# Attention's y: two f32r parts for its centring and turning, the second output half ahead of it, and a later place for the weight split

## The chip, the cores and the metric

One Trainium2 chip with eight cores. The kernel runs as one program on all eight: each of four batch rows lies on two cores, each of which hands back one half of the row's tokens. The time is that of the slowest core, in device microseconds.

## The reference, cut to what matters

The model is two layers of retention (attention without a softmax) with a feed-forward stage, then a quantized cross product and a last feed-forward stage. The change touches retention alone (and the names of four signals in the last stage):

```
for i in range(L):                                  # L = 2
    xn = layer_norm(x, ln_gamma, ln_beta)
    ret = msr(xn, Wq[i], Wk[i], Wv[i], Wg[i], Wo[i], gn_gamma[i], gn_beta[i], D) + x
    ...
def msr(x, Wq, Wk, Wv, Wg, Wo, gg, gb, D):          # 8 heads of 64
    q, k, v = ...                                   # x @ Wq, x @ Wk, x @ Wv
    scores = jnp.einsum('bnhd,bmhd->bhnm', q, k) * D
    y = jnp.einsum('bhnm,bmhd->bnhd', scores, v)
    y = group_norm(y, gg, gb)                       # per head: (y - mean) * rsqrt(var + eps)
    return silu(x @ Wg) * y @ Wo
```

## The kernel before, in words

Nearly every product is made of three f32r products: each operand is kept as a high part (rounded to f32r) and a low part (what the rounding left), and the function split_product adds high x high, high x low and low x high in PSUM (lines 210, 211, 212). A high part is made on ScalarE or GpSimd, a low part on VectorE (the helper low, line 1138) or GpSimd.

A layer's retention is eight items, numbered 0 to 7. An item is a chunk c of 128 columns (two heads) and a half h of the 512 tokens; their order is (0,0) (1,0) (0,1) (1,1) (2,0) (3,0) (2,1) (3,1). The two layers run the same items; n counts them through both. The order of work is written out by hand for each engine in its own function attn_item. On TensorE an item n has, in this order:

- kv_rows: the rows of k and v (with the turning of an earlier y inside, line 472);
- role: the query's columns; then values(n-1), which gives y of the item before in bank 4 (lines 440 to 450; ahead of role in items 6 and 7); then key_turn (line 391);
- the first half of the output products of item n-2 (attn_out, lines 210 to 212 with w_out); sum_turn(n-1), which multiplies y of item n-1 by a matrix that subtracts the mean over the head, and turns it at the same time (line 463); the second half of the output products;
- scores(n) (line 420), in items of h = 0 the key's state (line 407), then gate_role(n).

In items 1 and 7 eight transposes of the normed rows stand next to sum_turn (ln_turn, line 343).

y's way, engine by engine: ScalarE copies bank 4 to y_parts (y_copy, line 919); TensorE's sum_turn; ScalarE squares (y_square, line 925); VectorE sums the squares (y_sum, lines 1259 and 1261); GpSimd raises to the power -1/2 (line 1715); VectorE scales (y_scale, line 1267); TensorE turns it back in the next item (line 472). In the same time the scores are masked on VectorE (mask_scores, line 1292, twice), ScalarE makes their high parts (diag_hi, line 980), and VectorE and GpSimd make one low part each (lines 1138 and 1753).

The input weights of a chunk (w_in: q, k, v and gate columns) are loaded whole and split in two halves: GpSimd does the first, ScalarE (high) and VectorE (low) the second. SPLIT_IN_AT says in which item a chunk is split: chunk 2 in item 3, chunk 3 in item 4; items 4 and 5 are the first to use them, and kv_rows waits there for both halves:

```
            def weights_in(g):
                pe.wait_ge(s["wa_lo_rest"], g + 1)
                pe.wait_ge(s["wa_lo_first"], g + 1)
...
                elif h == 0:
                    weights_in(g)
```

wa_lo_rest is counted up by VectorE's part of the split, which stands behind the low part of the query in attn_item. SyncE's queue holds the loads in the order of the chunks; each load of a weight buffer waits for the low parts of the chunk that lay in it before.

Of the kernel before, what the change touches and what calls it, by code (L numbers as in the profile page):

```python
# [5 lines left out]
P = 128  # L6
# [55 lines left out]
y_copied y_squared y_summed y_eps y_pow y_normed y_affine y_gated gated_hi gated_low a_added  # L62
# [9 lines left out]
r_hi r_low r_logits r_copied r_top r_gap r_exp r_den r_rden r_w2 r_comb  # L72
# [3 lines left out]
def decoder_kernel(nc, x, wa_attn, wb_attn, wa_ffn, wb_ffn, params, b2, consts, decay,  # L76
# [6 lines left out]
    with ExitStack() as ctx:  # L83
# [25 lines left out]
        yT = sb("y_parts", [P, 2, HALF], f32)  # L109
# [10 lines left out]
        centre = sb("centre_stacked", [P, HEAD], f32)  # L120
# [206 lines left out]
        def _(pe):  # L327
# [66 lines left out]
            def key_state(n):  # L394


                if n:
                    pe.wait_ge(s["y_copied"], n)
# [26 lines left out]
            def values(n):  # L425
# [7 lines left out]
                if h == 0:  # L433
                    pe.wait_ge(s["st_sum"], first_half_index(n) + 1)
                else:
                    pe.wait_ge(s["y_copied"], n)
# [16 lines left out]
            def sum_turn(n):  # L453

                pe.wait_ge(s["y_copied"], n + 1)
                if n and n % NI < NI - 1:
                    pe.wait_ge(s["gated_low"], n)
                elif n == 0:
                    pe.wait_ge(s["centre_set"], 1)
                for t in range(HT):  # L460
                    for r in range(2):
                        at_ = (t * 2 + r) * HEAD
                        mm = pe.matmul(y_bank(n)[:, at_:at_ + HEAD], yT[:, r, t * P:(t + 1) * P], centre[:, :], start=True, stop=True)  # L463
                mm.then_inc(s["a_summed"], 1)
# [26 lines left out]
            def attn_item(l, i):  # L491
# [31 lines left out]
                if 2 <= i < NI - 2:  # L523
                    attn_out(n - 2, (0,))
                if i >= 1:
                    sum_turn(n - 1)
                if 2 <= i < NI - 1:
                    attn_out(n - 2, (1,) if i < NI - 2 else range(HT))
# [9 lines left out]
                scores(n)  # L538
                if i:
# [321 lines left out]
        def _(act):  # L861
# [55 lines left out]
            def y_copy(n):  # L917
                act.wait_ge(s["a_values"], n + 1)
                act.activation(yT[:, :, :].rearrange("p r n -> p (r n)"), bank[4][:, :], ACT.Copy).then_inc(s["y_copied"], 1)
# [12 lines left out]
            def attn_item(l, i):  # L932
# [57 lines left out]
                if i >= 2:  # L990
                    y_square(n - 1)
# [7 lines left out]
                if i == NI - 1:  # L999
                    diag_hi(1)  # L1000
                    ln_affine(2 * l + 1, 0, ATTN_LN_BANKS, (2, 3))
                if i:
# [126 lines left out]
        def _(dve):  # L1129
# [124 lines left out]

            def y_sum(n):
# [54 lines left out]
            def attn_item(l, i):  # L1310
# [23 lines left out]
                if i == NI - 2:  # L1334
                    split_out(chunk_of(2 * l, SPLIT_OUT_ATTN[i]))
                dve.wait_ge(s["q_hi"], n + 1)
                low(qT[:, n % 2, 1, :], bank[1][:, 0:HALF], qT[:, n % 2, 0, :]).then_inc(s["q_low"], 1)
                if i in SPLIT_IN_AT and i < NI - 1 and i:
                    split_in(chunk_of(2 * l, SPLIT_IN_AT[i]))
                dve.wait_ge(s["k_hi"], n + 1)  # L1340
                low(kT[:, n % 2, 1, :], bank[0][:, 0:HALF], kT[:, n % 2, 0, :]).then_inc(s["k_low"], 1)
                if n == 1:
# [35 lines left out]
                low(S_diag[:, 0, 1, :], bank[2][:, 0:SCORED], S_diag[:, 0, 0, :]).then_inc(s["diag_low"], 1)  # L1378
                if i == NI - 1:
                    ln_low(2 * l + 1, 0, 0)  # L1380
                    ln_split(2 * l + 1, 0, (2,))
                    y_sum(n - 1)
                    y_scale(n - 1)
# [253 lines left out]
            def combine():  # L1637
                dve.wait_ge(s["r_exp"], 1)
                dve.tensor_scalar(rt[:, 2, :], rt[:, 1, :], 1.0, None, ALU.add).then_inc(s["r_den"], 1)
                dve.wait_ge(s["r_den"], 1)  # L1640
                dve.reciprocal(rt[:, 3, :], rt[:, 2, :]).then_inc(s["r_rden"], 1)
                dve.wait_ge(s["r_rden"], 1)
                dve.tensor_tensor(rt[:, 4, :], rt[:, 1, :], rt[:, 3, :], ALU.mult).then_inc(s["r_w2"], 1)
                dve.wait_ge(s["r_w2"], 1)
                dve.tensor_tensor(rt[:, 5, :], rt[:, 3, :], rt[:, 4, :], ALU.add).then_inc(s["r_comb"], 1)
                dve.wait_ge(s["r_comb"], 1)
# [276 lines left out]
```

## Time and profile before

| | |
|---|---|
| time, median of 3 runs | 515.62 us (515.42 to 567.93) |
| the profiled execution | 515.13 us |
| its span, slowest core | 513.3 us (512.2 to 513.3 over the cores) |
| TensorE busy | 496.0 us, 97% |
| VectorE busy | 354.6 us, 69% |
| ScalarE busy | 209.0 us, 41% |
| GpSimd busy | 240.7 us, 47% |
| chain that ended last | TensorE 77%, VectorE 8%, issue 6%, GpSimd 5% |

The span is from the first to the last instruction of a core; the time has 1.8 us around it. Ends of products are modelled, so that their durations overlap: the pace of a row of products is read from their starts. PE is TensorE, PEld its weight loads, DVE VectorE, ACT ScalarE, POOL GpSimd. Item 3 of the first layer runs on TensorE from about 45.0 to 55.9 us, item 4 to 67.3 us.

### The profile page before, as it was taken

To read this page: it belongs to the slowest core of one execution; us is meant where nothing else is said; L and a number is where in the kernel's file an instruction comes from. 1 tells how busy PE (TensorE), PEld (TensorE's weight loads), DVE (VectorE), ACT (ScalarE), POOL (GpSimd) and SP (SyncE) were. 2 spreads that over 40 slices of the span, in tenths; PEclk is the share of its full clock that TensorE was granted. 3 is DMA by queue.
4 is the path that set the end of the run, shared out by engine and by line. 5 is a ranking of instruction groups with operands and counts; after the bars stand their busy time and mean duration, and the time that the engine had idled before them with its cause. 6 is when DMAs were issued, how large, how long until landed. Compare 5 with 4: busy or idle time off the path is not lost.

```text
span 513.3 us, 8796 instructions; the slowest of 8 cores (512.2 to 513.3 us)
## 1 busy us (share of the span) xinstructions
PE 496.0 (97%) x3506; PEld 436.4 (85%) x3506; DVE 354.6 (69%) x579; ACT 209.0 (41%) x396; POOL 240.7 (47%) x177
## 2 busy tenths in 40 slices
PE   7899999999999999999999999999998989999997
PEld 3799999997999998999999888999985446999996
DVE  5886667778575183866676776387597984788883
ACT  3355545573243223454554643144331631343220
POOL 1345732772563254237527733632564502664751
PEclk9999999999999999999999999999999999999999
DMA  8605205415224011033025583223024000164721
GB/s 229 210 2 123 83 1 155 137 40 164 84 83 110 13 35 48 1 106 102 2 75 172 155 266 115 82 72 94 1 84 123 1 1 1 52 197 123 214 74 41
DMA packets 10616, 47.07 MB, mean 92 GB/s; under 512 B 1744, under 2 KB 2128, under 8 KB 6352
## 3 DMA queue, kind: packets, MB, share of 16 engines
q1 hardware_dynamic: 10288, 46.42, 29.8%
q8 instruction: 28, 0.46, 0.4%
q10 hardware_dynamic: 288, 0.09, 0.1%
q14 instruction: 12, 0.10, 0.1%
HBM read 45.99 MB, written 0.52 MB: 91 GB/s over the span
## 4 chain that ended last, share of the span: by engine, by line
PE 77%; DVE 8%; issue 6%; POOL 5%; ACT 2%; DMA 1%; SPq 0%; POOLq 0%; DVEq 0%
PE bank L210 22%; PE bank L212 21%; PE bank L211 21%; PE bank L420 2%; PE bank L463 2%; POOL ffn_hidden L1711 2%; DMA raw_in<-wa_attn_dram 1%; PE bank L447 1%; PE bank L407 1%; DVE ffn_hidden L1138 1%; POOL y_rstd L1715 1%; DVE w_in L1138 1%; PE bank L343 1%; DVE x_turned L1138 1%; PE bank L472 1%
## 5 line engine op out<-in xcount | busy, mean ns | idle before, releaser
L210 PE MATMUL bank<-x_turned,w_in 128*128 128x256 f32 x528 | 152.4, 289 | 1.9 <-DVE x_turned L1138 1.0
L212 PE MATMUL bank<-x_turned,w_in 128*128 128x256 f32 x528 | 149.3, 283 | 0.0
L211 PE MATMUL bank<-x_turned,w_in 128*128 128x256 f32 x528 | 149.3, 283 | 0.0
L210 PEld LDWEIGHTS bank<-x_turned,w_in 128*128 128x128 f32 x528 | 100.9, 191 | 7.2 <-issue 3.0
L1711 POOL TENSOR_TENSOR ffn_hidden<-hidden,one 128x512 fp32r<-128x512 f32 x41 | 51.5, 1259 | 108.5 <-ACT hidden L1023 70.6
L211 PEld LDWEIGHTS bank<-x_turned,w_in 128*128 128x128 f32 x528 | 101.0, 191 | 0.4
L212 PEld LDWEIGHTS bank<-x_turned,w_in 128*128 128x128 f32 x528 | 101.0, 191 | 0.0
L1138 DVE TENSOR_TENSOR ffn_hidden<-hidden,ffn_hidden 128x512 fp32r<-128x512 f32 x41 | 56.7, 1392 | 49.9 <-POOL ffn_hidden L1711 49.9
L210 PE MATMUL bank<-w_out,ffn_hidden 128*128 128x512 f32 x164 | 64.7, 395 | 0.0
L211 PE MATMUL bank<-w_out,ffn_hidden 128*128 128x512 f32 x164 | 64.1, 391 | 0.0
L212 PE MATMUL bank<-w_out,ffn_hidden 128*128 128x512 f32 x164 | 63.9, 389 | 0.0
L1743 POOL TENSOR_TENSOR w_in<-raw_in,w_in 128x1024 fp32r<-128x1024 f32 x23 | 59.8, 2600 | 1.5
L1023 ACT ACTIVATE hidden<-bank,params 128x256 f32<-128x256 f32 x64 | 30.2, 474 | 69.6 <-PE bank L212 69.4
L1138 DVE TENSOR_TENSOR w_in<-raw_in,w_in 128x1024 fp32r<-128x1024 f32 x24 | 46.6, 1943 | 3.0 <-ACT w_in L871 1.7
L1711 POOL TENSOR_TENSOR w_in<-raw_in,one 128x1024 fp32r<-128x1024 f32 x23 | 44.4, 1930 | 7.0 <-PE bank L212 4.8
L210 PE MATMUL bank<-w_in,x_turned 128*128 128x256 f32 x128 | 37.3, 291 | 2.8 <-DVE w_in L1138 1.4
L887 ACT ACTIVATE w_out<-raw_out 128x1024 fp32r<-128x1024 f32 (+2 forms) x25 | 29.9, 1197 | 23.6 <-PE bank L212 23.6
L1138 DVE TENSOR_TENSOR w_out<-raw_out,w_out 128x1024 fp32r<-128x1024 f32 (+2 forms) x27 | 36.4, 1353 | 2.1 <-ACT w_out L887 1.7
L212 PEld LDWEIGHTS bank<-w_out,ffn_hidden 128*128 128x128 f32 x164 | 30.8, 188 | 6.6
L212 PE MATMUL bank<-w_in,x_turned 128*128 128x256 f32 x128 | 36.2, 283 | 0.0
L211 PE MATMUL bank<-w_in,x_turned 128*128 128x256 f32 x128 | 36.2, 283 | 0.0
L210 PEld LDWEIGHTS bank<-w_out,ffn_hidden 128*128 128x128 f32 x164 | 30.9, 188 | 6.0 <-issue 0.4
(236 smaller groups left out, 907.7 us busy)
## 6 DMA issues: line engine op xcount, KB each, us to landing
raw_in<-wa_mlp_dram SPq DMA_DIRECT2D x9, 1024.0 KB, 7.5
raw_in<-wa_ffn_dram SPq DMA_DIRECT2D x8, 1024.0 KB, 9.5
raw_out<-wb_ffn_dram SPq DMA_DIRECT2D x8, 1024.0 KB, 7.2
raw_in<-wa_attn_dram SPq DMA_DIRECT2D x7, 1024.0 KB, 6.9
raw_out<-wb_mlp_dram SPq DMA_DIRECT2D x9, 512.0 KB, 4.6
raw_out<-wb_attn_dram SPq DMA_DIRECT2D x8, 256.0 KB, 2.8
raw_in<-wa_attn_dram SPq DMA_DIRECT2D x2, 512.0 KB, 8.0
quant_area_attn<-quant_w_dram SPq DMA_DIRECT2D x1, 1024.0 KB, 6.5
```

What stands on the lines that cost most here:

```text
L210: pe.matmul(out_, wh, vh, start=start, stop=False)
L211: pe.matmul(out_, wh, vl, start=False, stop=False)
L212: return pe.matmul(out_, wl, vh, start=False, stop=stop)
L343: mm = pe.transpose(bank[banks[k // 2]][:, at_ + t * P:at_ + (t + 1) * P], xn[:, t, k * P:(k + 1) * P], ident[:, :])
L407: mm = pe.matmul(bank[4][:, 0:4 * HEAD], kR[:, part, t, :], v, start=(t, part) == (0, 0), stop=(t, part) == (HT - 1, 1))
L420: mm = pe.matmul(bank[2 + r][:, j * HALF:HALF + j * P], kT[rows, n % 2, kp, keys], qT[rows, n % 2, qp, rest], start=(kp, qp) == (0, 0), st ...
L463: mm = pe.matmul(y_bank(n)[:, at_:at_ + HEAD], yT[:, r, t * P:(t + 1) * P], centre[:, :], start=True, stop=True)
L887: act.activation(WB[:, g % 2, 0, 0:n], rawB[:, g % 2, 0:n], ACT.Copy).then_inc(s["wb_hi"], 1)
L1023: act.activation(hid[:, ft, :], bank[ft][:, 0:HALF], ACT.Gelu_apprx_tanh, bias=b1[:, l * CHUNKS + c, ft:ft + 1]).then_inc(s["f_gelu"], 1)
L1138: return dve.tensor_tensor(dst, full, f(hi), ALU.subtract)
L1711: return pool.tensor_tensor(hi, full, one[:, 0:1].to_broadcast([P, n]), ALU.mult)
L1743: pool.tensor_tensor(WA[:, g % 2, 1, 0:WSPLIT], rawA[:, g % 2, 0:WSPLIT], f(WA[:, g % 2, 0, 0:WSPLIT]), ALU.subtract).then_inc(s["wa_lo_fi ...
```

## The change

y goes to its sums as two f32r parts. ScalarE's copy of bank 4 writes the high part (signal y_hi in place of y_copied), and VectorE writes the low part from bank 4 and the high part (y_low). The centring matrix is f32r, and sum_turn makes two f32r products, one per part, where it made one in f32. What waited until y was copied out of bank 4 now waits for y_low.

On TensorE, in items 2 to 5, both halves of the output products go ahead of sum_turn. In item 7 sum_turn(n-1) goes behind ln_turn and scores; ScalarE's y_square goes behind the second ln_affine there.

On VectorE y_low(n-1) stands between the low parts of the query and of the key in items 1 to 5, ahead of the output weights' split in item 6, behind the key's low part in item 7; y_low of item 7 itself stands between y_sum and y_scale of item 6. Its part of the input weights' split moves, in items 3 and 4, from behind the query's low part to behind the low part of the first masked scores.

The four signals of the router's weights become one that is counted up four times.

```diff
@@ -106,7 +106,7 @@
         vdec = sb("v_decayed_rows", [P, HT, 2, HEAD], f32)
-        yT = sb("y_parts", [P, 2, HALF], f32)
+        yT = sb("y_parts", [P, 2, 2, HALF], f32r)
         sg = sb("gate_silu", [P, 2, HALF], f32)
@@ -117,7 +117,7 @@
         ident2 = sb("ident_stacked", [P, HEAD], f32)
-        centre = sb("centre_stacked", [P, HEAD], f32)
+        centre = sb("centre_stacked", [P, HEAD], f32r)
         mask = sb("causal", [P, SCORED], f32)
@@ -395,7 +395,7 @@
                 if n:
-                    pe.wait_ge(s["y_copied"], n)
+                    pe.wait_ge(s["y_low"], n)
                 if n % NI == 0:
@@ -433,7 +433,7 @@
                 else:
-                    pe.wait_ge(s["y_copied"], n)
+                    pe.wait_ge(s["y_low"], n)
                 for r in range(2):
@@ -452,7 +452,8 @@
-                pe.wait_ge(s["y_copied"], n + 1)
+                pe.wait_ge(s["y_hi"], n + 1)
+                pe.wait_ge(s["y_low"], n + 1)
                 if n and n % NI < NI - 1:
@@ -460,7 +461,9 @@
                         at_ = (t * 2 + r) * HEAD
-                        mm = pe.matmul(y_bank(n)[:, at_:at_ + HEAD], yT[:, r, t * P:(t + 1) * P], centre[:, :], start=True, stop=True)
+                        for part in range(2):
+                            mm = pe.matmul(y_bank(n)[:, at_:at_ + HEAD], yT[:, part, r, t * P:(t + 1) * P], centre[:, :],
+                                           start=part == 0, stop=part == 1)
                 mm.then_inc(s["a_summed"], 1)
@@ -521,11 +524,11 @@
                     ln_turn(2 * l, 1, ATTN_LN_BANKS)
                 if 2 <= i < NI - 2:
-                    attn_out(n - 2, (0,))
-                if i >= 1:
+                    attn_out(n - 2)
+                if 1 <= i < NI - 1:
                     sum_turn(n - 1)
-                if 2 <= i < NI - 1:
-                    attn_out(n - 2, (1,) if i < NI - 2 else range(HT))
+                if i == NI - 2:
+                    attn_out(n - 2)
                 if n:
                     pe.wait_ge(s["masked"], 2 * n)
@@ -536,6 +539,8 @@
                     ln_turn(2 * l + 1, 0, ATTN_LN_BANKS)
                 scores(n)
+                if i == NI - 1:
+                    sum_turn(n - 1)
                 if i:
                     if h == 0:
@@ -916,7 +921,7 @@
                 act.wait_ge(s["a_values"], n + 1)
-                act.activation(yT[:, :, :].rearrange("p r n -> p (r n)"), bank[4][:, :], ACT.Copy).then_inc(s["y_copied"], 1)
+                act.activation(yT[:, 0, :, :].rearrange("p r n -> p (r n)"), bank[4][:, :], ACT.Copy).then_inc(s["y_hi"], 1)
@@ -987,7 +992,7 @@
                 if i == 0:
                     gate_silu()
-                if i >= 2:
+                if 2 <= i < NI - 1:
                     y_square(n - 1)
                 if i == NI - 1:
@@ -999,6 +1004,7 @@
                     diag_hi(1)
                     ln_affine(2 * l + 1, 0, ATTN_LN_BANKS, (2, 3))
+                    y_square(n - 1)
                 if i:
                     gate_silu()
@@ -1252,6 +1258,11 @@
+            def y_low(n):
+                dve.wait_ge(s["y_hi"], n + 1)
+                low(yT[:, 1, :, :].rearrange("p r n -> p (r n)"), bank[4][:, :],
+                    yT[:, 0, :, :].rearrange("p r n -> p (r n)")).then_inc(s["y_low"], 1)
+
             def y_sum(n):
@@ -1332,13 +1343,16 @@
                     ln_rows(2 * l + 1, 0)
                 if i == NI - 2:
+                    y_low(n - 1)
                     split_out(chunk_of(2 * l, SPLIT_OUT_ATTN[i]))
                 dve.wait_ge(s["q_hi"], n + 1)
                 low(qT[:, n % 2, 1, :], bank[1][:, 0:HALF], qT[:, n % 2, 0, :]).then_inc(s["q_low"], 1)
-                if i in SPLIT_IN_AT and i < NI - 1 and i:
-                    split_in(chunk_of(2 * l, SPLIT_IN_AT[i]))
+                if 1 <= i < NI - 2:
+                    y_low(n - 1)
                 dve.wait_ge(s["k_hi"], n + 1)
                 low(kT[:, n % 2, 1, :], bank[0][:, 0:HALF], kT[:, n % 2, 0, :]).then_inc(s["k_low"], 1)
+                if i == NI - 1:
+                    y_low(n - 1)
                 if n == 1:
                     state_low(0)
@@ -1376,10 +1390,13 @@
                 dve.wait_ge(s["diag_hi"], 2 * n + 1)
                 low(S_diag[:, 0, 1, :], bank[2][:, 0:SCORED], S_diag[:, 0, 0, :]).then_inc(s["diag_low"], 1)
+                if i in SPLIT_IN_AT and 0 < i < NI - 1:
+                    split_in(chunk_of(2 * l, SPLIT_IN_AT[i]))
                 if i == NI - 1:
                     ln_low(2 * l + 1, 0, 0)
                     ln_split(2 * l + 1, 0, (2,))
                     y_sum(n - 1)
+                    y_low(n)
                     y_scale(n - 1)
                 if n and h == 0:
@@ -1636,14 +1653,14 @@
-                dve.tensor_scalar(rt[:, 2, :], rt[:, 1, :], 1.0, None, ALU.add).then_inc(s["r_den"], 1)
-                dve.wait_ge(s["r_den"], 1)
+                dve.tensor_scalar(rt[:, 2, :], rt[:, 1, :], 1.0, None, ALU.add).then_inc(s["r_weights"], 1)
+                dve.wait_ge(s["r_weights"], 1)
...
```

## Rows read from the trace of the kernel before

**Rows 1.** Busy us of each engine in item 4, granted clock (PEclk).

```profile
55.93:67.26 11.33, 11.33 (x96) 10.63 (x95) 6.66 (x15) 5.57 (x13) 8.62 (x6) 1.00 0.15 54
```

**Rows 2.** Order of time, item 3, TensorE: start, duration, engine, line.

```profile
51.41 0.39 PE L211 MATMUL bank<-w_out,y_gated_parts 128*128 128x512 f32 x1
...
51.87 1.01 PE L463 MATMUL bank<-centre_stacked,y_parts 128*128 128x64 f32 x8
...
52.70 0.48 PE L210 MATMUL bank<-w_out,y_gated_parts 128*128 128x512 f32 x1
...
53.24 0.40 PE L212 MATMUL bank<-w_out,y_gated_parts 128*128 128x512 f32 x1
...
53.57 0.91 PE L420 MATMUL bank<-attn_work 64*128 64x256 f32 x12
...
55.93 0.28 PE L210 MATMUL bank<-w_in,x_turned 128*128 128x256 f32 x1
```

**Rows 3.** Order of time, item 3, the other engines.

```profile
50.61 1.97 DVE L1138 TENSOR_TENSOR w_in<-raw_in,w_in 128x1024 fp32r<-128x1024 f32 x1
...
51.13 0.60 ACT L919 ACTIVATE y_parts<-bank 128x512 f32<-128x512 f32 x1 [0.58 <-PE bank L447]
...
54.11 1.01 POOL L1715 TENSOR_TENSOR y_rstd<-y_var_eps,minus_half 128x4 f32<-128x4 f32 x1 [0.94 <-DVE y_var_eps L1261]
...
55.50 0.55 DVE L1292 TENSOR_TENSOR masked_scores<-bank,causal 128x384 f32<-128x384 f32 x1
...
55.96 0.55 DVE L1138 TENSOR_TENSOR attn_work<-bank,attn_work 128x384 fp32r<-128x384 f32 x1
```

**Rows 4.** Order of time, item 4.

```profile
62.73 1.01 PE L463 MATMUL bank<-centre_stacked,y_parts 128*128 128x64 f32 x8
...
64.19 0.42 DVE L1259 TENSOR_REDUCE y_square_sums<-y_squares 128x4 f32<-128x256 f32 x1 [0.44 <-ACT y_squares L925]
...
64.42 0.91 PE L420 MATMUL bank<-attn_work 64*128 64x256 f32 x12
...
64.89 1.01 POOL L1715 TENSOR_TENSOR y_rstd<-y_var_eps,minus_half 128x4 f32<-128x4 f32 x1 [0.19 <-DVE y_var_eps L1261]
...
67.26 0.28 PE L210 MATMUL bank<-w_in,x_turned 128*128 128x256 f32 x1
```

**Rows 5.** VectorE's weight split with GpSimd idle, from a feed-forward item.

```profile
151.36 1.23 DVE L1138 TENSOR_TENSOR w_in<-raw_in,w_in 128x1024 fp32r<-128x1024 f32 x1
```

**Rows 6.** GpSimd in items 3 and 4: the weight split, the second scores.

```profile
49.10 2.39 POOL L1743 TENSOR_TENSOR w_in<-raw_in,w_in 128x1024 fp32r<-128x1024 f32 x1
...
57.00 1.01 POOL L1753 TENSOR_TENSOR attn_work<-masked_scores,attn_work 128x384 fp32r<-128x384 f32 x1 [1.88 <-ACT attn_work L980]
```

**Rows 7.** Weight loads by form: busy us, mean ns of one, idle before.

```profile
L463 PEld LDWEIGHTS bank<-centre_stacked,y_parts 128*128 128x128 f32 x128 | 15.5, 191 | 1.5 <-ACT y_parts L919 1.5
...
L447 PEld LDWEIGHTS bank<-attn_work 128*128 128x128 f32 x64 | 11.4, 189 | 0.9 <-DVE attn_work L1138 0.6
...
L692 PEld LDWEIGHTS bank<-ident_bf,quant_area_h 128*128 128x128 bf16 x16 | 1.0, 97 | 2.1 <-POOL quant_area_h L1837 1.2 <-ACT quant_area_attn L1061 0.6
```

**Rows 8.** Order of time, item 2's y: an f32r product of 128 columns and the next.

```profile
50.13 0.27 PE L447 MATMUL bank<-attn_work 128*128 128x128 f32 x1
50.24 0.33 PE L440 MATMUL bank<-attn_work 128*128 128x256 f32 x1
```

**Rows 9.** Order of time, item 1: y's copy and its sums.

```profile
29.37 0.58 ACT L919 ACTIVATE y_parts<-bank 128x512 f32<-128x512 f32 x1
...
30.05 1.06 PE L463 MATMUL bank<-centre_stacked,y_parts 128*128 128x64 f32 x8
```

**Rows 10.** TensorE's first products.

```profile
1.46 6.59 PE L823 MATMUL bank<-warm 128*128 128x512 bf16 x16 [1.46 <-DVE warm L1130]
```

**Rows 11.** TensorE's last product.

```profile
509.65 0.39 PE L212 MATMUL bank<-w_out,ffn_hidden 128*128 128x512 f32 x1
```

**Rows 12.** Granted clock at the end of the span.

```profile
512.50:512.70 0.20, 0.00 (x0) 0.00 (x0) 0.00 (x0) 0.00 (x0) 0.00 (x0) 0.93 0.01 0
```

More of the change, by code:

```diff
@@ L61 @@
 k_copied q_hi q_low k_hi k_low kr_hi kr_low v_decayed v_hi v_low st_sum st_hi st_low masked diag_hi diag_low diag_low_pool g_silu centre_set
-y_copied y_squared y_summed y_eps y_pow y_normed y_affine y_gated gated_hi gated_low a_added
+y_hi y_low y_squared y_summed y_eps y_pow y_normed y_affine y_gated gated_hi gated_low a_added
 f_head f_gelu f_hi f_low f_out f_added b2_added
@@ L71 @@
 m_gate m_up m_silu m_prod m_ghi m_glow m_out m_routed m_final
-r_hi r_low r_logits r_copied r_top r_gap r_exp r_den r_rden r_w2 r_comb
+r_hi r_low r_logits r_copied r_top r_gap r_exp r_weights
 """.split()
@@ L1638, in combine @@
                 dve.wait_ge(s["r_exp"], 1)
-                dve.tensor_scalar(rt[:, 2, :], rt[:, 1, :], 1.0, None, ALU.add).then_inc(s["r_den"], 1)
-                dve.wait_ge(s["r_den"], 1)
[L1641 to L1646, printed above, removed]
+                dve.tensor_scalar(rt[:, 2, :], rt[:, 1, :], 1.0, None, ALU.add).then_inc(s["r_weights"], 1)
+                dve.wait_ge(s["r_weights"], 1)
+                dve.reciprocal(rt[:, 3, :], rt[:, 2, :]).then_inc(s["r_weights"], 1)
+                dve.wait_ge(s["r_weights"], 2)
+                dve.tensor_tensor(rt[:, 4, :], rt[:, 1, :], rt[:, 3, :], ALU.mult).then_inc(s["r_weights"], 1)
+                dve.wait_ge(s["r_weights"], 3)
+                dve.tensor_tensor(rt[:, 5, :], rt[:, 3, :], rt[:, 4, :], ALU.add).then_inc(s["r_weights"], 1)
+                dve.wait_ge(s["r_weights"], 4)
             def mlp_item(j):
```

## The prediction

> **What bounds the kernel now.** I read the busy time by stage first, then the order of time of two attention items, then the loads of TensorE by form. In item 4 of the first layer TensorE is busy from end to end (11.33 us of 11.33) at the full granted clock [rows 1], so in attention a microsecond counts when it is added to or taken from TensorE's stream, or when TensorE has to wait. VectorE is busy for about 60% there: it has room, but its queue is in order, and where an operation stands in that queue decides when others see its result. Two places of that queue are touched.
>
> **The weight split, moved later.** Chunk 2 of the input weights is split in item 3 and used by the first product of item 4: the key and value rows wait for VectorE's low part (wa_lo_rest). Chunk 3 is split in item 4 and used by item 5's first product in the same way. Now the split runs at 50.61 for 1.97 us, done at 52.58, and item 4's rows start at 55.93: 3.35 us to spare [rows 2, 3]. After the change it stands behind the low part of the first masked scores, and that operation starts at 55.96, after item 4's rows have begun [rows 2, 3]. The scores must come off TensorE, be masked and be split before the weight's split may start, and TensorE has only the gate's products to do meanwhile. So TensorE must wait at items 4 and 5 of both layers, four times.
>
> How long, worked out from T, the start of y's sums in the new order:
> - From the sums to VectorE's row sums 1.46 us (62.73 to 64.19), to the power on GpSimd 0.70 (64.89) [rows 4]; from there over y's scaling to the second mask 1.39 (54.11 to 55.50), to the low part of the first scores 0.46 (55.96), and one such operation again, 0.46, before the next [rows 3]. The split starts at T + 4.47.
> - The split lasts 1.23 us where GpSimd is idle [rows 5]. I take that value: the nearest GpSimd operation, its low part of the second scores, comes some 0.26 us behind the split. In its present place the split takes 1.97 us because GpSimd's own split (2.39 us from 49.10) is still running when it starts [rows 3, 6]. The low part ends at T + 5.70; about 0.1 us is taken for the signal and the first load. TensorE starts at T + 5.80.
> - TensorE alone would be there sooner. The sums take 0.83 us (51.87 to 52.70), 0.10 more to the scores (53.24 + 0.23 to 53.57), and from the scores to the next rows it is 2.36 us in item 3 (53.57 to 55.93) and 2.84 in item 4 (64.42 to 67.26), which has the state's products too [rows 2, 4]: T + 3.29 and T + 3.77.
> - The waits are 2.51 and 2.03 us, 4.5 a layer, **9.1 us** in all. The second layer runs the same items.
>
> What the split feeds on other queues is covered: SyncE's next load of raw_in waits for it and is issued some 6 us later than now, for weights that are split only at the end of the layer; GpSimd's low part behind it is wanted by an item that itself stands 2 us.
>
> **The sums.** Each of the 16 items had four f32 products that the trace shows as eight passes of 64 columns; now eight f32r products of 64 columns. A load for the old passes takes 191 ns, an f32r load of 128 columns 189 (line 447, whose operands are f32r in the program though the trace prints f32) [rows 7]: eight loads before, eight after. The eight passes in 0.83 us are 0.104 us each [rows 2]. An f32r product of 128 columns behind such a load holds its successor up for 0.11 us (50.13 to 50.24) [rows 8], half of what 512 columns take [rows 2], for a quarter of the columns, so it is the loads that set this pace. So I take **0 us**. The bound above is that 0.11, 0.05 us more an item. Below, a pace that shrinks as a bf16 load's 97 ns does against 191 [rows 7]: 0.104 x 97 / 191 = 0.053 each, 0.41 us less an item.
>
> The Trainium skill ("TensorE: Matmul & The Clock Gate", section "Weight-path perf modes — Fast Weight Load (FWL) and DoubleRow") has 128-column loads of every type but FP32 take the fast way. Here the bf16 load is the short one and f32r's is as long as f32's, so by the rows f32r is not among the fast. By the page's rule the sums would fall by what the first rival is priced at.
>
> **The second output half ahead of the sums.** In items 2 to 5 it costs TensorE nothing and fills the time in which y is copied and split. T is 51.87 + 3 x 0.23 = 52.56; y's high part is ready at 51.73 (51.13 + 0.60), and the low part, a 512-column operation on PSUM, should take what two 256-column ones would less one start, about 0.7: 52.46 [rows 2, 3]. It fits, by 0.1 us. Scores then start at 52.56 + 0.93 = 53.49 where they started at 53.57: 0.08 us, eight times, **-0.6 us**. VectorE's low part of k, behind the new operation, ends near 52.85, before the scores; if y's low part came 0.3 us later, each of the eight items would lose 0.2.
>
> **Item 1 has no such cover.** Its high part is ready at 29.95 and its sums started at 30.05 [rows 9]; with 0.7 us more on VectorE they start near 30.7. That is 0.65 us a layer, of which part comes back because the next item waits for y's rows anyway: **+0.9 us** for both, bounds 0 and 1.4.
>
> **Items 6 and 7.** In item 6 the low part is taken before the output weights' split and the query's low part, with the query's products (1.4 us) as cover: 0. In item 7 the next stage's rows are turned, and the scores done, before the sums, so masks and the turned rows come about 0.6 us sooner. Against that, the scores now wait for k's low part some 0.3 us, and the last y's low part ends just before its sums are due; y's scaling behind it on VectorE waits too, and its turning is two groups of products later. I take **-0.4 us** for both layers, bounds -1.2 and +1.0. The four shared signals of the router's weights change names, not waits: 0.
>
> **The clock.** The waits are long enough to ask about it. At the end of the run the last product ends at 510.04 and the granted clock falls from 1.0 to 0.5 (2.4 to 1.2 GHz) at 512.67, 2.6 us later; at the start 16 products of 512 columns take 6.59 us, 0.41 each, against 0.23 at full clock [rows 2, 10 to 12]. My waits of 2.0 and 2.5 us come near that idle time. One fall costs between nothing and the start's loss, 16 x 0.18 = 2.9 us, and the middle is 1.5. The slowest of eight cores counts, and each core has four such waits; I take two falls, **+3.0 us**, bounds 0 and 4 x 2.9.
>
> The same page of the Trainium skill ("What's actually happening") says that the array's default is half the pulses and that activity releases it. No stretch of this trace holds a wait of 2 us inside attention, so no row here shows it inside a run; the end of the run agrees.
>
> Sum: 9.1 + 0 - 0.6 + 0.9 - 0.4 + 3.0 = +12.0 us. The profiled execution took 515.13 us (its span 513.3), so 527.1; the median is 0.5 above it: **527.6 us**, 2.3% more. Without a fall of the clock it is 524.6.
>
> **The rivals.**
> - *The sums get cheap* (not slower by 2%): f32r loads go at the bf16 pace. 16 x 0.41 = 6.5 us less: 518.1 without falls, 521.1 with two. Where the clock falls twice it takes the time back under 2% from 0.11 us an item on. For it: the bf16 loads of 97 ns; against it: the f32r loads of 189 [rows 7]. Chance 0.08.
> - *The clock holds*: the waits are as worked out but no core's clock falls, or the waits are a little shorter: 522 to 525.5. For it: both waits are shorter than the idle time ahead of the fall at the end. Chance 0.27.
> - *GpSimd gets in first*: its low part of the second scores (1.01 us [rows 6]) starts before the weight's split and holds it up, as its split does now. The lead is only 0.26 us. Then each wait is 1.25 us longer, 5 us more in all, and falls of the clock at three or four of them: 532 to 536. Chance 0.13.
> - *The split isn't what TensorE waits for*: the key and value rows would start without it. Then only the small terms stay, 515 to 516, or down to 510 with cheap sums. The wait on wa_lo_rest speaks against it. Chance 0.04.
>
> **How the numbers follow.** The forecast, waits with one to three falls in the slowest core, 525.5 to 531, has 0.48. The range is **521 to 535**: it leaves out the last rival, most of the cheap sums and the top of the GpSimd case. A measurement of this kernel can tell about 2%, 10.3 us, from no change: the line is at 525.9. Slower: 0.46 of the forecast, 0.13 and 0.02 of the others, 0.61. Faster by 2% needs the last rival with more than its price: 0.02. Within 2%: 0.37.
>
> **What would show it.** Right: in items 4 and 5 of both layers TensorE's first product waits for VectorE's w_in, 2 to 2.6 us each; the sums' line keeps eight passes of about 0.10 us; granted clock below 1.00 in the stretch right behind such a wait. Wrong: loads of the sums near 100 ns each; no wait at items 4 and 5; waits near 3.5 us with GpSimd's low part ahead of the split; or y's sums waiting on VectorE in items 2 to 5, which would mean that the cover of 0.1 us was not there.

## The result, and the profile after

The changed kernel takes **529.72 us** in the median of eight runs, the kernel before 515.85. Some runs had a whole die at a lower clock, on the chips of the experiments nearly all of them, so those runs are left out here, and the experiments are read on cores that had the full clock in attention and by ratios of medians within the same rounds. (Intervals are 95%, by resampling the runs; "the slowest of cores 0 to 3" is its median over the executions.) What is left is 525.82 to 530.52 us (median 528.71) against 515.19 to 516.81, a ratio of **1.023, 95% interval 1.021 to 1.026**: slower. 527.6 was forecast. The profiled execution took 530.52 us, its slowest core 528.7, so it is the longest of those five.

The cores of the changed kernel (span, mean granted clock) differ as they didn't before:

```profile
core 2: 521.0 us, clock 0.999
core 3: 528.7 us, clock 0.987
...
core 6: 520.9 us, clock 1.000
core 7: 521.5 us, clock 1.000
```

Cores 2, 6 and 7 run attention at full clock and show the waits alone; core 3 shows what comes on top. (The clock is given as a share of the full one.)

**Where the time goes.** Take as an item's length the distance from the first product of its key and value rows to that of the next item's (55.93 to 67.26 for item 4 of before [rows 2, 4]); item 7 reaches to the next layer's first item. In us:

| item | 1 | 2 | 3 | 4 | 5 | 6 | 7 |
|---|---|---|---|---|---|---|---|
| layer 1: before, core 7 | 10.72 | 11.17 | 10.86 | 11.33 | 10.90 | 10.90 | 105.97 |
| after, core 7 | 11.43 | 10.77 | 13.27 | 13.40 | 10.96 | 10.92 | 105.48 |
| after, core 3 | 11.43 | 10.76 | 13.27 | 14.93 | 12.48 | 10.91 | 105.46 |
| layer 2: before, core 7 | 10.09 | 10.50 | 10.88 | 11.36 | 10.91 | 10.91 | to the end 240.66 |
| after, core 7 | 10.66 | 10.38 | 13.27 | 13.39 | 10.99 | 10.91 | 240.22 |
| after, core 3 | 10.66 | 10.37 | 13.27 | 14.92 | 12.48 | 10.92 | 240.16 |

On core 7 items 3 and 4 are longer by 2.41, 2.07, 2.39 and 2.03: 8.9 us, where the span grew by 8.2 (513.3 to 521.5). The other items of both layers add up to nearly nothing, and the first item began 0.65 us earlier in this execution (12.08 us against 12.73). Core 3 has the same waits and then, in items 4 and 5 of both layers, four times about 1.52 us more: 6.1 us. The rest of its distance to core 7 is a first item that began 1.2 us later (13.28). Core 1 has all four too; its first item began at 11.84, and it ends at 527.3.

The order of time of item 3 on core 7 of the changed kernel (columns as in [rows 2, 3], to be read beside them):

```profile
50.79 0.60 ACT L924 ACTIVATE y_parts<-bank 128x512 fp32r<-128x512 f32 x1 [0.58 <-PE bank L447]
...
51.42 0.69 DVE L1144 TENSOR_TENSOR y_parts<-bank,y_parts 128x512 fp32r<-128x512 f32 x1 [1.06 <-ACT y_parts L924]
...
51.99 0.39 PE L212 MATMUL bank<-w_out,y_gated_parts 128*128 128x512 f32 x1
52.22 1.05 PE L465 MATMUL bank<-centre_stacked,y_parts 128*128 128x64 f32 x8
...
53.20 0.91 PE L420 MATMUL bank<-attn_work 64*128 64x256 f32 x12
...
55.46 0.28 PE L212 MATMUL bank<-x_turned,w_in 128*128 128x256 f32 x1
...
56.26 0.55 DVE L1144 TENSOR_TENSOR attn_work<-bank,attn_work 128x384 fp32r<-128x384 f32 x1
...
56.73 1.22 DVE L1144 TENSOR_TENSOR w_in<-raw_in,w_in 128x1024 fp32r<-128x1024 f32 x1
56.98 1.83 POOL L1770 TENSOR_TENSOR attn_work<-masked_scores,attn_work 128x384 fp32r<-128x384 f32 x1 [1.55 <-ACT attn_work L985]
...
58.00 0.39 PE L210 MATMUL bank<-w_in,x_turned 128*128 128x256 f32 x1 [2.26 <-DVE w_in L1144]
```

Read it from the bottom. Item 4's first product waits 2.26 us for VectorE's split, which starts at 56.73 because the low part of the scores, and before it the whole way of y and the masks, stand ahead of it. TensorE had nothing left after 55.46. The view counts the wait from the modelled end of that product; by starts, the next could have gone 0.12 later, at 55.58, so 2.42 us are lost, as the table says. Further up, y's low part ends at 52.11, just as the last output product is under way: the sums don't wait for it. Item 4 repeats it:

```profile
65.58 1.03 PE L465 MATMUL bank<-centre_stacked,y_parts 128*128 128x64 f32 x8
...
70.13 1.22 DVE L1144 TENSOR_TENSOR w_in<-raw_in,w_in 128x1024 fp32r<-128x1024 f32 x1
70.47 1.74 POOL L1770 TENSOR_TENSOR attn_work<-masked_scores,attn_work 128x384 fp32r<-128x384 f32 x1 [1.70 <-ACT attn_work L985]
...
71.40 0.38 PE L210 MATMUL bank<-w_in,x_turned 128*128 128x256 f32 x1 [1.83 <-DVE w_in L1144]
```

TensorE's waits in attention on core 7 (us in total, times, longest). One of the five for w_in is at the start of the kernel and was there before (1.4):

```profile
PE bank L210 <- DVE w_in L1144: 9.6, 5, 2.3
PE bank L465 <- issue: 0.9, 2, 0.6
```

The windows view of items 4 and 5, first on core 7, then on core 3, then on core 3 in short steps behind the wait that ends at 59.19, and last on core 4 around the end of its wait at 57.86. Columns, as in [rows 1]: the stretch and its length; busy us and instructions of TensorE, of its weight loads, of VectorE, ScalarE and GpSimd; the granted clock; DMA share and GB/s.

```profile
58.00:71.40 13.40, 11.57 (x95) 10.85 (x95) 6.81 (x16) 5.77 (x14) 8.44 (x7) 1.00 0.22 79
71.40:82.36 10.96, 10.96 (x90) 10.42 (x91) 6.45 (x15) 4.36 (x11) 3.26 (x4) 1.00 0.00 0
...
59.19:74.12 14.93, 13.10 (x95) 12.38 (x95) 6.82 (x16) 5.77 (x14) 8.39 (x7) 0.89 0.22 71
74.12:86.60 12.48, 12.48 (x91) 11.95 (x92) 6.43 (x15) 4.34 (x11) 3.25 (x4) 0.86 0.00 0
...
59.60:60.20 0.60, 0.60 (x7) 0.60 (x7) 0.00 (x0) 0.00 (x0) 0.60 (x2) 1.00 0.00 0
60.20:60.80 0.60, 0.60 (x6) 0.60 (x6) 0.00 (x0) 0.00 (x0) 0.60 (x1) 0.84 1.56 218
60.80:61.40 0.60, 0.60 (x4) 0.60 (x4) 0.00 (x0) 0.00 (x0) 0.60 (x1) 0.50 0.07 27
...
63.80:64.40 0.60, 0.60 (x6) 0.60 (x6) 0.00 (x0) 0.36 (x2) 0.49 (x1) 0.81 0.04 14
...
57.60:57.80 0.20, 0.00 (x0) 0.00 (x0) 0.20 (x1) 0.00 (x0) 0.20 (x1) 0.71 0.00 0
57.80:58.40 0.60, 0.54 (x2) 0.54 (x3) 0.00 (x1) 0.00 (x0) 0.60 (x1) 0.50 0.00 0
```

Item 4 against [rows 1]: the same work, in 13.40 instead of 11.33 us, 1.83 of them idle. On core 3 the granted clock (PEclk) is still 1.00 when TensorE goes on at 59.19, falls to 0.50 (1.2 GHz) at about 60.6 and is back at about 64.0. There TensorE is busy from end to end and slow, which the busy share alone would hide. The moment of the fall differs from wait to wait: 1.3 to 1.6 us behind the end of the wait in seven of the eight falls at item 4, already 0.2 us ahead of it on core 4, where TensorE was still idle, and 0.1 to 0.3 us behind it in the six falls at item 5. An item after a wait is 13.4 or 14.9 us (item 4), 10.97 or 12.5 (item 5), and next to nothing between: a fall costs about 1.52 us. Over the eight cores 8 of 16 items 4 and 6 of 16 items 5 show it; cores 1 and 3 have all four of their own, cores 2, 6 and 7 none. Two more falls stand behind the waits of 1.87 and 2.46 us that cores 0 and 5 had at the start of the kernel, ahead of anything that the change touches.

The sums (busy us, mean ns; beside [rows 7]), and item 1 (beside [rows 9]), both on core 7:

```profile
L465 PE MATMUL bank<-centre_stacked,y_parts 128*128 128x64 f32 x128 | 16.8, 276 | 1.3 <-issue 0.9 <-DVE y_parts L1144 0.4
L465 PEld LDWEIGHTS bank<-centre_stacked,y_parts 128*128 128x128 f32 x128 | 15.5, 191 | 4.1 <-issue 3.2 <-ACT y_parts L924 0.8
```

```profile
28.72 0.58 ACT L924 ACTIVATE y_parts<-bank 128x512 fp32r<-128x512 f32 x1
29.34 0.69 DVE L1144 TENSOR_TENSOR y_parts<-bank,y_parts 128x512 fp32r<-128x512 f32 x1 [0.60 <-ACT y_parts L924]
...
30.13 1.05 PE L465 MATMUL bank<-centre_stacked,y_parts 128*128 128x64 f32 x8 [0.56 <-issue]
```

There are 128 loads of 191 ns, as before. In item 1 nothing covers the 0.69 us of the low part: 0.56 us of wait.

### The profile page after: what moved, and what is told of

It reads as the page before. It is cut to its first block, busy times and chain, and to the rows that moved or that the text cites. A ratio compares the mean times of both kernels' runs of the same rounds, so it can differ in the third digit from the quotient of the medians.

```text
span 528.7 us, 8806 instructions; the slowest of 8 cores (520.9 to 528.7 us)
## 1 busy us (share of the span) xinstructions
PE 501.6 (95%) x3506; PEld 443.8 (84%) x3506; DVE 360.4 (68%) x595; ACT 209.7 (40%) x396; POOL 240.5 (45%) x177
## 4 chain that ended last, share of the span: by engine, by line
PE 76%; DVE 12%; issue 4%; POOL 4%; ACT 2%; DMA 2%; SPq 0%; DVEq 0%; POOLq 0%
PE bank L210 22%; PE bank L211 21%; PE bank L212 21%; PE bank L465 2%; PE bank L420 2%; DVE w_in L1144 2%; DMA raw_in<-wa_attn_dram 2%; DVE x_turned L1144 1%; PE bank L447 1%; POOL ffn_hidden L1728 1%; PE bank L475 1%; DVE ffn_hidden L1144 1%; POOL y_rstd L1732 1%; PE bank L343 1%; DVE attn_work L1144 1%
## 5 line engine op out<-in xcount | busy, mean ns | idle before, releaser
L210 PE MATMUL bank<-w_in,x_turned 128*128 128x256 f32 x128 | 40.2, 314 | 11.4 <-DVE w_in L1144 9.7
L1144 DVE TENSOR_TENSOR w_in<-raw_in,w_in 128x1024 fp32r<-128x1024 f32 x24 | 42.8, 1785 | 3.4 <-ACT w_in L876 2.0
L212 PE MATMUL bank<-w_in,x_turned 128*128 128x256 f32 x128 | 38.6, 302 | 0.0
L211 PE MATMUL bank<-w_in,x_turned 128*128 128x256 f32 x128 | 38.5, 301 | 0.0
L210 PEld LDWEIGHTS bank<-w_in,x_turned 128*128 128x128 f32 x128 | 26.8, 209 | 13.2 <-DVE w_in L1144 10.7
L212 PEld LDWEIGHTS bank<-w_out,ffn_hidden 128*128 128x128 f32 x164 | 30.8, 188 | 6.6
```

The lines of the kernel that those rows point to most:

```text
L210: pe.matmul(out_, wh, vh, start=start, stop=False)
L211: pe.matmul(out_, wh, vl, start=False, stop=False)
L212: return pe.matmul(out_, wl, vh, start=False, stop=stop)
L1144: return dve.tensor_tensor(dst, full, f(hi), ALU.subtract)
```

## The experiments

The theory is that four waits for the moved split, and falls of the clock behind them, are the whole loss. Its rivals are that the second f32r part costs as much, or that the reordering does.

**The split back in its old place** (in VectorE's attn_item, as all edits of the split below):

```diff
                 low(qT ...).then_inc(s["q_low"], 1)
+                if i in SPLIT_IN_AT and 0 < i < NI - 1:
+                    split_in(chunk_of(2 * l, SPLIT_IN_AT[i]))
                 if 1 <= i < NI - 2:
                     y_low(n - 1)
...
                 low(S_diag ...).then_inc(s["diag_low"], 1)
-                if i in SPLIT_IN_AT and 0 < i < NI - 1:
-                    split_in(chunk_of(2 * l, SPLIT_IN_AT[i]))
```

> The changed kernel with VectorE's part of the weight split back where it was, behind the query's low part, all else kept. Theory (the loss is TensorE's wait for the moved split, with falls of the clock behind it): the four waits of 2.0 to 2.4 us are gone, the granted clock is 1.00 in attention. y's low part now stands behind the split in items 3 and 4 and its sums wait some 0.75 us, four times: 517 to 520 us. Rival (y's low part and the two-part sums cost a good part of it): the time stays above 523.

Measured: median 541.96 us against 538.25, spans of cores 0 to 3 517 to 523. The slowest of these four is 521.7, against 516.3 for the kernel before: 5.4 us more, which on the 515.6 that the forecast started from is 521.0, between the theory's 520 and the rival's 523. The waits for the split are gone, and another stands in their place: items 3 and 4 take 12.19 and 12.07 us without a fall, 1.33 and 0.74 more than before, in which the sums wait for y's low part, up to 1.2 us each. Why it is more than the 0.75 expected, item 3 shows in order of time:

```profile
49.03 2.39 POOL L1760 TENSOR_TENSOR w_in<-raw_in,w_in 128x1024 fp32r<-128x1024 f32 x1
...
49.93 2.57 DVE L1144 TENSOR_TENSOR w_in<-raw_in,w_in 128x1024 fp32r<-128x1024 f32 x1
...
52.43 0.68 DVE L1144 TENSOR_TENSOR y_parts<-bank,y_parts 128x512 fp32r<-128x512 f32 x1
...
53.21 1.05 PE L465 MATMUL bank<-centre_stacked,y_parts 128*128 128x64 f32 x8 [1.16 <-issue]
```

VectorE's split starts 0.9 us into GpSimd's and lasts 2.57 us instead of 1.22; y's low part stands behind it in VectorE's queue. And the clock fell behind these short waits too, which the theory had excluded: item 3 took 13.3 to 13.7 us on some cores.

**The split's move alone**, in the kernel before: the same lines behind diag_low, the rest unchanged.

> The kernel before with nothing changed but the place of VectorE's part of the weight split in items 3 and 4, now behind the low part of the first masked scores. Theory: TensorE waits about 1.8 us ahead of item 4 and 2.05 ahead of item 5, in both layers, 7.7 us, so 523.6 without falls of the clock and 524 to 529 with one to three in the slowest core. Rival (the loss needs y's low part or the new order): below 519.

Measured: median 545.0 us against 538.25, spans 520.4 to 525.4 on cores 0 to 3, the slowest of the four 522.7 to 525.4. Items 3 and 4 take 12.55 and 13.44 us against 10.86 and 11.33, 7.6 us for the four, and falls are in item 5 only, behind 8 of the 32 waits of all eight cores. That is the theory; the rival's 519 is out. The move alone makes 7.6 of the 8.9 us of waiting, and falls of the clock with it.

**The split directly behind the key's low part**, in the changed kernel, in two runs: the lines that are behind q_low above stand behind k_low.

> The changed kernel with the weight split in items 3 and 4 directly behind the key's low part, so behind y's low part but ahead of the row sums and masks. Theory: no wait of TensorE for the split and none of the sums for y's low part, so only the small terms are left (items 1 and 2 about +0.8 us, item 7 and after about -0.9): 515 to 517 us. Rival (y's low part on VectorE costs by itself): 518 or more.

> The changed kernel with VectorE's weight split moved forward to directly behind the low part of the key, timed a second time, beside its neighbours. On die 0 of the first run its attention items were as long as before but for item 4 (+0.3 us). Theory (the four waits, with the clock's falls behind them, are the whole loss): the time of the kernel before within 3 us, 514 to 518. Rival (something else in the change costs time too): 520 or more.

Measured: 535.19 us against 538.25 in the first run, where the times of the kernel before scatter from 533.68 to 564.33, and 536.08 against 535.60 in the second, ratio 1.001 (0.999 to 1.003). The slowest of cores 0 to 3 is within 0.1 us of the kernel before's in both. Items 1 to 6 of layer 1 are at 11.45, 10.73, 10.83, 11.62, 10.85 and 10.92 us, and there is no fall in attention on those of cores 0 to 3 that had the full clock there (six in the two runs). So with two f32r parts, the new order and item 7's, but the split 4.4 us earlier behind the start of the sums, nothing is lost: the theory holds. Item 4 stays 0.29 us longer, for a reason that comes back twice below (order of time, item 4):

```profile
62.98 1.26 DVE L1144 TENSOR_TENSOR w_in<-raw_in,w_in 128x1024 fp32r<-128x1024 f32 x1
63.12 1.71 POOL L1790 TENSOR_TENSOR attn_work<-k_rows,attn_work 128x256 fp32r<-128x256 f32 x1
...
64.98 0.71 PE L407 MATMUL bank<-attn_work 128*128 128x256 f32 x4 [0.26 <-POOL attn_work L1790]
```

GpSimd's operation takes 0.74 us alone (at 64.33 in the changed kernel); beside VectorE's split, which began 0.14 earlier, 1.71, as if it had begun when the split was nearly done. The key's state waits for it.

**The waits filled.** Products of constants run in bank 0 ahead of the wait; their result is overwritten.

```diff
+                if i in (4, 5):
+                    pe.wait_ge(s["k_low"], n)
+                    warm_up(bank[0], 10 if i == 4 else 8)
                 if n == 0:
                     pe.wait_ge(s["wa_lo_first"], 1)
                 elif h == 0:
                     weights_in(g)
```

> The changed kernel with products of constants on TensorE, into a bank that is free, while it would wait for the split: ten of 512 columns (2.15 us) ahead of item 4 and eight (1.7 us) ahead of item 5, both layers. They give nothing to the result. Theory (falls of the clock cost about 1.5 us each on top of the waits): the wait stays and the clock holds, so all cores end like those three of the changed kernel whose clock held, spans 520.5 to 523 us, and the time is 522 to 525. Rival (the falls come from elsewhere or cost nothing): 527 to 531, clocks of 0.99 in some cores as without the filling.

> The changed kernel with 10 and 8 constant products of 512 columns put ahead of the wait in items 4 and 5, timed a second time. The products fill the wait and end about when the weights are split. Theory (the waits cost about 2.2 us each, and each fall of the clock behind one another 1.6 to 1.9): no fall, every core at 520.5 to 523 in span, time 522 to 525.5, some 5 us less than the changed kernel. Rival (filling the wait changes nothing, the low clock has another cause): 527 to 531.

**The changed kernel on another of these chips**, unedited, as a control:

> The changed kernel itself, on the chip on which the experiments ran, as the control for the filled waits. Theory (each of the four waits can be followed by a fall of the clock, 1.52 us each, and by nothing when it is filled): falls behind 8 to 20 of the 32 waits of the eight cores, where the filled waits had none; items without a fall 13.27 and 13.40 us, with one 1.5 longer. Rival (that chip's clock does not fall behind such waits, so the filled waits showed nothing): 2 falls or fewer.

Measured: with the waits filled, items 3, 4 and 5 take 13.26, 13.40 and 10.96 us on all eight cores in both runs: 64 waits, no fall. On the same chip the waits of the split's move alone, which are not filled, had 8 in 32. The control, on another chip, has 6 in 32, all in item 4 (14.84 to 14.94 us against 13.40), fewer than its theory expected but more than its rival allowed; with the profile above that is 20 in 64. The fill delays nothing and TensorE stays at 1.00. Item 3's end, then the window of item 4:

```profile
55.54 2.10 PE L831 MATMUL bank<-warm 128*128 128x512 bf16 x9
...
57.72 0.39 PE L210 MATMUL bank<-w_in,x_turned 128*128 128x256 f32 x1
```

```profile
57.50:70.90 13.40, 13.25 (x102) 11.55 (x102) 6.76 (x16) 5.77 (x14) 8.44 (x7) 1.00 0.25 79
```

What it saves in the time as a whole isn't settled. The slowest of cores 0 to 3 is 8.8 and 8.7 us behind the kernel before's with the waits filled (525.1 against 516.3, 524.8 against 516.1), in the control the slowest of cores 4 to 7 is 11.9 behind (528.6 against 516.7): some 3 us saved, but on two different chips. The ratio of the times of all eight cores was 1.011 (0.973 to 1.020) and 1.017 (1.015 to 1.041) for the filled waits and 1.019 (1.018 to 1.023) for the control.

**The order alone.** y in one f32 part, no y_low, the split behind q_low; both output halves ahead of the sums, and item 7 as changed. This is the arithmetic of the kernel before. (Of the edit, the part in the sums.)

```diff
-        yT = sb("y_parts", [P, 2, 2, HALF], f32r)
+        yT = sb("y_parts", [P, 2, 2, HALF], f32)
-        centre = sb("centre_stacked", [P, HEAD], f32r)
+        centre = sb("centre_stacked", [P, HEAD], f32)
...
-                pe.wait_ge(s["y_low"], n + 1)
-                        for part in range(2):
-                            mm = pe.matmul(...)
+                        mm = pe.matmul(y_bank(n)[...], yT[:, 0, r, t * P:(t + 1) * P], centre[:, :], start=True, stop=True)
```

> The changed order of work alone: y is copied in one f32 part as before and its low part is left out, the sums are four f32 products as before, the weight split is behind the low part of the query as before; both output halves go ahead of the sums, and item 7 is ordered as in the change. Theory (the price of the second part is VectorE's operation in item 1 and nothing on TensorE; the order gains in item 7 alone): item 1 as long as before, items 2 to 6 within 0.1 us, item 7 0.4 to 0.5 us shorter, 513.5 to 515.5 in all. Rival (the low part's place on VectorE costs the other items too, hidden in the changed kernel's numbers): 512 or less.

> The changed order of work alone, a second time in more rounds: in its first run the layers' items 3 were 0.1 us longer than before, items 4 and 5 0.1 shorter, item 7 and the way to the next layer 0.54 shorter. Theory: 1.5 to 2 us less than the kernel before in the same rounds, a ratio of 0.996 to 0.998. Rival (a gain in item 7 that is taken back at the end of the attention stage): 0.999 to 1.001.

Measured: ratios 0.997 (0.994 to 0.999) and 0.997 (0.996 to 0.999): faster by 0.3%, which is the theory. Items 1 to 6 at 10.70, 11.13, 10.96, 11.27, 10.81 and 10.91 us; item 7 105.43, 0.54 less than before. Three of the items 2 to 5 gain 0.04 to 0.11 us each, as the second output half was to bring; item 3 loses 0.1, because the scores now come earlier than the key's low part, which stands behind the split. In item 5 the eight f32 passes take 0.93 us to the scores' first product:

```profile
73.41 1.00 PE L463 MATMUL bank<-centre_stacked,y_parts 128*128 128x64 f32 x8
...
74.34 0.91 PE L420 MATMUL bank<-attn_work 64*128 64x256 f32 x12
```

Against them stand 0.98 us for eight f32r passes (52.22 to 53.20, above): 0.05 us more an item.

**One f32r part in the sums**, y's low part left out of them but still made; the split behind the key's low part. The edit in sum_turn is the one above, with yT and centre left in f32r.

> The changed kernel with the weight split directly behind the low part of the key, and y's low part left out of the sums (it is still made): four f32r products of 64 columns an item in place of eight. Theory (each pass costs its load, 0.11 us, and an f32r pass costs no less than an f32 pass): 0.44 us less in each of 16 items, 6 to 7 us less than with both parts, 508 to 511. Rival (f32r passes are cheap and the pace of the sums is set by something else, the wait for y or the filling of the array): less than 3 us less, 513 to 516.

Measured: 533.41 against 536.08 us for two parts in the same rounds, 2.7 less where 6 to 7 were expected, so the number is the rival's (less than 3). But its reason, cheap passes, isn't what the trace shows. The price per pass is as the theory had it: 61.81 to 62.32 is 0.51 us for four, and items 3, 5 and 6 are 10.40, 10.43 and 10.47 us, each 0.42 to 0.45 shorter than with two parts. But item 4 is 12.05, 0.43 longer:

```profile
61.81 0.58 PE L464 MATMUL bank<-centre_stacked,y_parts 128*128 128x64 f32 x4
61.94 1.70 DVE L1142 TENSOR_TENSOR w_in<-raw_in,w_in 128x1024 fp32r<-128x1024 f32 x1
62.32 0.91 PE L420 MATMUL bank<-attn_work 64*128 64x256 f32 x12
62.52 1.70 POOL L1788 TENSOR_TENSOR attn_work<-k_rows,attn_work 128x256 fp32r<-128x256 f32 x1
...
64.36 0.71 PE L407 MATMUL bank<-attn_work 128*128 128x256 f32 x4 [1.14 <-POOL attn_work L1788]
```

GpSimd again: its operation stands behind VectorE's split, and what TensorE gains ahead of it, it waits for here.

**One f32r part and no low part at all** (y is rounded, which leaves its low part out of the result), the split behind q_low; then the same with chunk 2 behind k_low in item 3 and chunk 3 behind q_low in item 4.

> The changed order of work with y as one f32r part: ScalarE's copy rounds y and its low part is neither made nor summed; four f32r products an item; the weight split is behind the low part of the query as before. Theory (a pass costs its load, 0.11 us, whatever its type; VectorE's low part cost item 1 and nothing else): items 2, 3, 5, 6 and 7 each 0.4 us shorter than with four f32 products in the same order, 6 us in all, 2 us less again for item 7 and the start: 506 to 509 where nothing disturbs a die. Rival (the time that the sums give up goes into a wait for VectorE or GpSimd, as in item 4 when the split stands behind the key): 510 or more.

> The changed order of work with y as one f32r part (its low part neither made nor summed), as in the run before, but chunk 2 of the weights is split behind the low part of the key in item 3 and chunk 3 behind the low part of the query in item 4. Theory (item 3 loses its 0.4 us because the split beside GpSimd's holds up the key's low part, for which the scores wait 0.6 us): item 3 at 10.4 us, item 4 at 11.1, some 1.1 us less than with both splits behind the query; against the kernel before in the same rounds a ratio of 0.989 to 0.992. Rival (the split behind the key holds GpSimd up in item 3 as it does in item 4): item 3 at 10.9 or more, a ratio of 0.993 or more.

Measured: the first 522.25 against 526.04, ratio 0.993 (0.991 to 0.994), the second 540.09 against 545.18 on another chip, 0.991 (0.990 to 0.992): both faster than the kernel before, by less than 2%. The first is 2.5% faster than the changed kernel in the same rounds (535.9 us). In it, items 5, 6, 2 and 1 are 0.48, 0.43, 0.27 and 0.2 us shorter than with the order alone, but item 3 isn't (10.97), item 4 is by 0.2 only (11.09), and item 7 isn't: mostly the rival. The second shows item 3 at 10.32, as its theory said, and then item 4 at 12.11, which neither said. Its ratio lies in the theory's range, but not because the theory held: the slowest of its cores 0 to 3, which had the full clock, takes 510.4 us against 513.3, 0.994. Item 4 of the first, then the sums of item 3 and item 4 of the second:

```profile
58.62 2.40 POOL L1746 TENSOR_TENSOR w_in<-raw_in,w_in 128x1024 fp32r<-128x1024 f32 x1
...
59.96 2.14 DVE L1141 TENSOR_TENSOR w_in<-raw_in,w_in 128x1024 fp32r<-128x1024 f32 x1
```

```profile
50.73 0.53 PE L463 MATMUL bank<-centre_stacked,y_parts 128*128 128x64 f32 x4
51.19 0.91 PE L420 MATMUL bank<-attn_work 64*128 64x256 f32 x12
...
58.79 2.40 POOL L1748 TENSOR_TENSOR w_in<-raw_in,w_in 128x1024 fp32r<-128x1024 f32 x1
...
59.10 3.17 DVE L1141 TENSOR_TENSOR w_in<-raw_in,w_in 128x1024 fp32r<-128x1024 f32 x1
...
62.75 0.90 PE L420 MATMUL bank<-attn_work 64*128 64x256 f32 x12 [1.17 <-DVE attn_work L1141]
```

The two cores began their first items at 11.66 and 11.47 us. Counted from there, TensorE comes to item 4 0.67 us earlier in the second (53.56 less 11.47 against 54.42 less 11.66), but GpSimd's split starts 0.36 later; VectorE's is stretched and ends 0.36 later with it (62.10, 62.27). The key's low part stands behind it, and the scores wait for that. So in item 4 it is GpSimd's split that sets the pace.

## Why the prediction was right, and where it was not

*The split moved later (9.1 us).* Right in place and size. T, the start of the sums, is 52.22; the split starts at T + 4.51 (4.47 worked out), lasts 1.22 (1.23), and TensorE goes on at T + 5.78 (5.80). By starts the waits cost 2.42 and 2.07 us (2.51 and 2.03). With the split put earlier again and the rest of the change kept, the loss is gone (split behind the key); the move done alone makes most of it (7.6 us and falls).

*GpSimd gets in first.* It did not: the split started 0.25 us ahead (56.73, 56.98), where 0.26 was worked out, and GpSimd's low part paid, 1.83 us for 1.01.

*The sums (0).* Mis-sized by 0 to 0.08 us an item, 0.7 us in 16 items against the order alone (to the scores of item 5, 0.98 us against 0.93), near the bound above. That the passes are eight as before, at the same pace, is right: half the f32r passes take half the time (0.51 us for four with y's low part still made, against 0.98), and where no low part is made four take 0.46 (50.73 to 51.19), half of the 0.93 for eight f32 passes. So an f32r pass costs what an f32 pass does, and the little that is lost comes with the making of y's low part; by which way, no run shows. That the loads set this pace fits their equal length of 191 ns, but no run changed the load alone.

*The second output half (-0.6).* It is there with the f32 part (0.04 to 0.11 us in three items of four); the two f32r parts used it up. The cover of 0.1 us was there: y's low part ends at 52.11, T is 52.22.

*Item 1 (+0.9).* +0.71 and +0.57, of which item 2 gives back 0.40 and 0.12: +0.76.

*Items 6 and 7 (-0.4).* -0.49 and -0.44, from item 7 alone: half a microsecond more than taken, within its bounds.

*The clock (+3.0).* The step that failed, within its bounds. A fall was taken at 1.5 us and costs 1.52, but 1.5 was the middle between nothing and 2.9, so that this fits is luck. The number of falls was off for the profiled execution: two "in the slowest core" is the mean of a core (14 in 32 waits, 1.75 for four), and the slowest of eight cores is one with many: core 3 had all four, 6.1 us. That, and a first item that began 0.55 us later than on the slowest core of the kernel before, is why the profiled execution took 530.5 where 527.1 was worked out. A core without falls came to 521.5 and the 1.8 around it, 523.3, against 524.1 worked out for the profiled execution (527.1 less 3.0). In the five undisturbed executions the slowest core is 2.5 to 7.2 us behind the 521.5 of core 7, which at 1.52 us a fall is an estimate of two to four falls. So how near the forecast came to the median of 528.71 depended on a count that changes from execution to execution.

What stays open: which waits are followed by a fall. The waits of item 4 are equally long on all cores, yet 8 of 16 in one run and 6 of 16 in another were. Shorter waits of 1.2 us were also followed by falls (the split back in its place, and item 4 of the last kernel), while with the split's move alone none of the 16 waits ahead of item 4 was. So the length of the wait doesn't decide it alone.

## What to carry to other kernels

Before moving an operation on a queue with room, ask which engine uses its result first and how much of that engine's work is left at the moment when the operation may start: here VectorE was 60% busy and TensorE still stood for 2.4 us. A wait of a couple of microseconds on TensorE cost up to 1.5 us more in clock here; price it for the core that is hit most, not for the mean. When a gain on TensorE doesn't arrive, look at the next engine whose work started no earlier, here GpSimd's split.

## What the runs showed of the hardware

- The clock fell to 0.50 between 0.2 us before and 1.6 us after TensorE was at work again, behind 14 of the 32 waits of 1.8 and 2.3 us in the profile of the changed kernel, and cost about 1.52 us each time. Products of constants in the wait kept it at 1.00 in 64 of 64.
- Two operations from SBUF on VectorE and GpSimd don't share, one waits: the split takes 1.22 us alone, 2.57 and 3.17 when it starts behind GpSimd's 2.40; GpSimd's 0.74 becomes 1.71 when it starts behind the split. The Trainium skill ("SBUF — State Buffer", section "SBUF: two separate sides") says that the shared port pair is an exclusive lock, which the operation that starts first holds for its whole length. The ends of these operations agree: the split ends 1.08 us behind GpSimd's (51.42 to 52.50, 61.19 to 62.27), GpSimd's operation 0.59 behind the split (64.24 to 64.83), each about 0.15 less than its length alone. y's low part, which reads PSUM, took 0.68 to 0.69 us throughout, also beside GpSimd's operations.
- Four f32r passes of 64 columns take 0.46 us to the scores where no low part of y is made, eight f32 passes 0.93; where it is made, four f32r passes take 0.51 and eight 0.98. The loads take 190 to 191 ns in both types.
